# Three attention layers: the shared bank's uses placed by a table, scores and the values' copy separated

## What was changed

A layer can now give a table `place`: for each round of a batch and each of the three slots, which uses of M stand there. The three layers give one. The register layer's fourth register step moves into the next batch ("last_reg"). The values (front 2) become "late": the first scores of a batch wait for queries and keys alone, the value products (and the register values) for the values. The register queries are made ahead of the maxima of their round.

```diff
+    def placed(name, n, b, kept):
+        if name[0] == "front":
+            return [("front", b + 1, name[1])] if b + 1 < B else []
+        if name[0] == "reg":
+            return [("reg", b, name[1])] if b < B else []
+        if name[0] == "last_reg":
+            return [("reg", b - 1, name[1])] if 1 <= b <= B else []
+        return [use for use in kept if use[0] == name[0]]
...
-        slots.append([uses[2::3], uses[0::3], uses[1::3]])
+        if place is None:
+            slots.append([uses[2::3], uses[0::3], uses[1::3]])
+        else:
+            kept = [use for use in uses if use[0] not in ("front", "reg")]
+            slots.append([[use for name in place[r][s] for use in placed(name, n, b, kept)] for s in range(3)])
...
-    def wait_front(eng, b):
+    def wait_front(eng, b, only_late=False):
         for who in "va":
-            taken = [("front", b, k) for k in range(len(front)) if front[k][0] == who and not made(b, k)]
+            taken = [("front", b, k) for k in range(len(front))
+                     if front[k][0] == who and not made(b, k) and (k in late) == only_late]
...
             def values(w):
+                if r == 0 and late:
+                    wait_front(pe, b, only_late=True)
...
                     elif step == 2:
                         wait_freed(pe, ("reg", b, 1))
+                        wait_front(pe, b, only_late=True)
...
                 if n < NR:
+                    if reg is not None and n % R == 0:
+                        reg_queries(n // R)
                     for u in range(2 if FILLS == 4 else 4):
                         maxima(n, u)
-                    if reg is not None and n % R == 0:
-                        reg_queries(n // R)
...
 # register layer
-                         ... wp, 2, mask=mask, reg=reg)
+                         ... wp, 2, mask=mask, reg=reg, late=(2,),
+                         place=[[[("last_reg", 3)], [("reg", 0)], []],
+                                [[("front", 0)], [("spread",)], []],
+                                [[("reg", 1)], [("project",)], [("front", 1)]],
+                                [[("front", 2)], [("reg", 2)], []]])
...
 # masked layer
+                         late=(2,), place=[[[("front", 1)], [("project",)], [("front", 0)]],
+                                           [[("spread",)], [("front", 2)], []]])
...
 # position layer
+                             late=(2,),
+                             place=[[[("front", 2)], [("front", 1)], [("front", 0), ("project",)]]])
```

More of the change, by code:

```diff
@@ L561, in attention_stream @@
                      stack=None,
-                     divide=False, made=lambda b, k: False):
+                     divide=False, made=lambda b, k: False, place=None, late=()):
     nc = g.nc
@@ L735, in scores @@
                     wait_front(pe, b)
+                    if b == 0 and late:
+                        wait_front(pe, 0, only_late=True)
                     if n_loads:
@@ L1291, in register_attention_layer @@
         attention_stream(g, ctx, "ra", 16, 16, groups, N, front, (0, 2, 3), q_of, k_of, lambda h, c, b: vz[:, b % 2, c, 32 * h:32 * h + 32], pair_slot,
-                         project(Wp, KD), add_to_stream(g, bias), wp, 2, mask=mask, reg=reg)
+                         project(Wp, KD), add_to_stream(g, bias), wp, 2, mask=mask, reg=reg, late=(2,),
+                         place=[[[("last_reg", 3)], [("reg", 0)], []],
+                                [[("front", 0)], [("spread",)], []],
+                                [[("reg", 1)], [("project",)], [("front", 1)]],
+                                [[("front", 2)], [("reg", 2)], []]])
 def project(W, chunks):
@@ L2314, in masked_attention_layer @@
                          lambda h: (h // 4, (h % 4) * DH, DH, True, True),
-                         product, add_to_stream(g, bo), wl, 7, mask=mask, load=load, n_loads=1, load_after=load_after)
+                         product, add_to_stream(g, bo), wl, 7, mask=mask, load=load, n_loads=1, load_after=load_after,
+                         late=(2,), place=[[[("front", 1)], [("project",)], [("front", 0)]],
+                                           [[("spread",)], [("front", 2)], []]])
 def position_attention_layer(g, out):
@@ L2416, in position_attention_layer @@
                              lambda h: (h // 2, (h % 2) * DH, DH, True, True),
-                             project(Wo, KD), finish, wl, 7, mask=mask, own_keys=True, divide=True)
+                             project(Wo, KD), finish, wl, 7, mask=mask, own_keys=True, divide=True, late=(2,),
+                             place=[[[("front", 2)], [("front", 1)], [("front", 0), ("project",)]]])
         expert_layer(g, out, lambda prefetch, prepare: layer_norm_phase(g, "npa", src=Y, dst=g.XN, gain=gain, shift=shift,
```

## What the kernel has to compute

```python
logits = jnp.einsum('bqhd,bkhd->bhqk', q * scale, k)                # register layer, N = 256
l = jnp.where(key_mask[:, None, None, :], logits, -jnp.inf)
a = jax.nn.softmax(l, axis=-1)
x_c = jnp.einsum('bhqk,bkhd->bqhd', a, v)                           # for tok_mask = pos and ~pos
reg_out = (x_pos[:, :REG] + x_neg[:, :REG]) * 0.5
out = concat([reg_out, tok_out]) @ W_proj + b_proj
...
scores = jnp.einsum('nhld,nhmd->nhlm', q, k) / np.float32(np.sqrt(HD))   # position layer
attn = jax.nn.softmax(scores, axis=-1)
o = jnp.einsum('nhlm,nhmd->nhld', attn, v)
out = o @ ow.T + ob
```

## Where the time went without the edit

| what | before |
|---|---|
| median time | 2501.05 us |
| the profiled execution: time, span, granted clock | 2504.42 us, 2502.6 us, 0.946 |
| TensorE busy over the span | 2104.7 us, 84% |
| VectorE, ScalarE, GpSimd busy | 51%, 40%, 11% |
| register layer, 155 to 424 us: TensorE, VectorE, ScalarE busy; clock | 220.47, 167.13, 162.29 us; 0.98 |
| masked layer, 1902 to 2084 us | 161.48, 92.38, 81.10 us; 1.00 |
| position layer, 2121 to 2225 us | 83.20, 51.71, 33.29 us; 0.97 |
| one product of 8 matmuls 128x256 (a front of 256 features, a projection) | 1.99 us |
| register layer, VectorE: copy of the queries; of the values (three instructions); two maxima | 1.41; 1.5; 1.28 us |
| masked layer: GpSimd's input to the spread ready, after the end of the scores of the round | some 0.6 us |
| position layer, VectorE: copy of the queries | 0.88 us |

### Its profile

One profiled execution on the slowest core, in us unless ns is written; L12 is line 12 of the kernel. 1 busy time (PEld: TensorE's weight loads), 2 busy tenths in 40 slices (PEclk: granted clock), 3 DMA queues, 4 the chain that ended last, 5 costly groups with the idle time before them and its releaser, 6 DMA issues. The chain is left out here.

```text
span 2502.6 us, 38309 instructions
## 1 busy us (share of the span) xinstructions
PE 2104.7 (84%) x14693; PEld 1560.5 (62%) x14693; DVE 1269.5 (51%) x2527; ACT 1006.7 (40%) x2844; POOL 273.0 (11%) x357
## 2 busy tenths in 40 slices
PE   6868788799997689689999999969998987874884
PEld 4545555566665479656666666557876766653673
DVE  5446665688886244445544445654435445451003
ACT  3235555577776145223333333442223443332212
POOL 0100000122121424200000000040001000002004
PEclk8979999999999899899999999989999999996986
DMA  3000000112122622330000000010011000021432
GB/s 124 18 1 1 1 1 14 48 36 55 40 51 68 229 69 72 100 128 9 9 9 9 1 9 1 1 30 1 1 49 43 18 9 20 1 87 69 163 99 72
DMA packets 87873, 110.53 MB, mean 44 GB/s; under 512 B 18088, under 2 KB 71344, under 8 KB 86800
## 3 DMA queue, kind: packets, MB, share of 16 engines
q1 hardware_dynamic: 82752, 94.52, 12.3%
q0 software_dynamic: 4944, 13.57, 1.6%
HBM read 77.77 MB, written 22.95 MB: 40 GB/s over the span
## 5 line engine op out<-in xcount | busy, mean ns | idle before, releaser
L898 ACT ACTIVATE ca_prob<-bank,ca_nmax 128x512 f32<-128x512 f32 x256 | 174.0, 690 | 74.7 <-DVE ca_nmax L965 74.7
L898 ACT ACTIVATE na_prob<-bank,na_nmax 128x257 f32<-128x257 f32 x256 | 118.0, 474 | 206.6 <-DVE na_nmax L965 206.6
L965 DVE TENSOR_REDUCE ca_nmax<-bank 128x1 f32<-128x512 f32 x256 | 163.9, 682 | 41.6 <-PE bank L755 41.6
L898 ACT ACTIVATE ra_prob<-bank,ra_nmax 128x256 f32<-128x256 f32 x256 | 118.2, 482 | 105.6 <-DVE ra_nmax L965 105.6
L769 PE MATMUL bank<-cst,ca_prob 128*128 128x128 f32 x1024 | 141.9, 280 | 6.8 <-DVE ca_pT L971 5.2
L769 PEld LDWEIGHTS bank<-cst,ca_prob 128*128 128x128 f32 x1024 | 112.2, 142 | 52.7 <-issue 44.4
L965 DVE TENSOR_REDUCE na_nmax<-bank 128x1 f32<-128x257 f32 x256 | 90.8, 417 | 82.6 <-PE bank L755 82.6
L2116 PE MATMUL bank<-sf_h,sf_W 128*128 128x512 f32 x512 | 120.4, 395 | 0.3 <-DVE sf_h L2188 0.3
L2010 PE MATMUL bank<-na_Wkv,na_cxT 128*128 128x512 f32 x256 | 115.4, 595 | 0.0
L2116 PEld LDWEIGHTS bank<-sf_h,sf_W 128*128 128x128 f32 x512 | 95.8, 187 | 24.3 <-DVE sf_h L2188 1.0
L2159 ACT ACTIVATE ln_sq<-bank,sf_sc 128x512 f32<-128x512 f32 x64 | 43.8, 690 | 130.3 <-PE bank L2116 119.9
(11 more groups left out here) (464 smaller groups left out, 4627.6 us busy)
## 6 DMA issues: line engine op xcount, KB each, us to landing
xl_w<-in_L_ffn_w SPq DMA_DIRECT2D x16, 1024.0 KB, 7.5
rf_sent<-rf_w SPq DMA_DIRECT2D x13, 390.0 KB, 6.2
rf_xin<-rf_sent SPq DMA_DIRECT2D x39, 128.0 KB
dp_cx<-in_ctx_tok SPq DMA_DIRECT2D x4, 1024.0 KB, 14.4
ca_v<-in_ctx_values SPq DMA_DIRECT2D x8, 512.0 KB, 4.7
rf_W<-in_L_ffn_w SPq DMA_DIRECT2D x8, 512.0 KB
rf_rows<-rf_back SPq DMA_DIRECT2D x8, 512.0 KB
na_Wkv<-in_L_xattn_Wkv SPq DMA_DIRECT2D x1, 4096.0 KB, 16.1
```

The source lines that it names most:

```text
L898: e = act.activation(prob[:, n % 2, u, hh * keys:(hh + 1) * keys], S[u][:, hh * keys:(hh + 1) * keys], ACT.Exp, bias=nmax[:, n % 2, u, hh: ...
L965: v.tensor_reduce(nmax[:, n % 2, u], S[u][:, 0:W].rearrange("p (h k) -> p h k", h=per), AX.X, ALU.max, negate=True).then_inc(maxed, 1)
```

## Expected

TensorE was taken to bound all three layers, its idle time coming mostly from one shared bank. Gains of 18, 14 and 11 us sum to 43; 7 taken off gives 2465 us, range 2448 to 2482.

## Timing with the edit

New time over old: 0.9781, so faster.

The kernel takes 2446.82 us (median of four, 2445.87 to 2451.76) where the kernel before takes 2502.32 us (2494.54 to 2507.6): a ratio of 0.9781, 95% interval [0.9764, 0.9799]. It is 55.5 us faster.

The account below looks back on a forecast made before the run.

Parts of the forecast that it names:

- the 7 us taken off at the end: Whole kernel: 7 us off the 43 us sum, as a denser TensorE may get less clock and in-order engines hand on delays.
- What bounds the layers: All three layers: TensorE, busy 220 of 269 us (register), 161 of 182 (masked), 83 of 104 (position); its idle time can be won.
- 2.3 kept per batch, 18 us: Register layer: four waits of TensorE, 4.7 us a batch, go; part comes back; 2.3 kept per batch, 18 us.
- what comes back: Register layer: round 0, without its 2 us query product, is held some 1.1 us; later rounds carry more before the second maxima.
- The masked layer, 14 us: Masked layer: two waits go, 2.6 us a batch; spread waits about 0.7 for GpSimd; 1.9 kept, eight batches, 14 us.
- The position layer, 11 us: Position layer: 3.4 us a round of waits go, 1 us new for the projection; 2.3 kept in five rounds, 11 us.
- The way to end slower: Two register rounds: vector copies (1.4 us each) before the second maxima hold scores, 22 us; about 2523 us; chance of slower 0.03.

## Review

### Why the prediction was right in its mechanism and too low in its sum

The main cause, shown: TensorE stood idle because consecutive products share one bank and each waits until the one before is copied out, and because the scores waited for a copy of the values that they do not read. In the register layer four such waits, 36.0 us, are gone. Putting scores, transposes or value products between such pairs, and separating the scores from the values, took 30.7 us out of the register layer (276.3 to 245.6 us, and 245.7 with that layer alone changed), 11.6 out of the masked and 11.3 out of the position layer. The new order does most of it: with the tables (and VectorE's earlier register queries) kept and the scores still waiting for the values, the three layers are 44.3 us shorter (29.4 + 3.7 + 11.2); letting the scores go ahead of the values' copy adds 9.3 us, 7.9 of them in the masked layer; the 1.3 in the register layer are busy time of TensorE and not waiting.

The Trainium skill, PSUM — Partial Sum Buffer, in the section "PSUM bank collisions raise a hardware error", has two engines on one bank and quadrant at once as an error; by that rule a product must wait for the copy out of its bank or take another bank. No run here shows such a collision.

The forecast was 2465 us with a range of 2448 to 2482 and a gain of 36 us; the kernel took 2446.82 us, 55.5 less than before and just under the range. Most of the 19.5 us between the two gains is the register layer (12.7) and the 7 us taken off at the end. Point by point:

- *What bounds the layers* (TensorE, with the win in its idle time): right. Idle time fell by 28.8, 10.6 and 7.6 us, 47.0 of the 53.6 us.
- *The register layer, "2.3 kept per batch, 18 us"*: this is the step that failed, as a size: the kept part is 30.7 us, 3.8 a batch. What was to be removed was right (the scores' wait for the values and three waits in the shared bank, 4.7 a batch or 37.6 us forecast; 36.0 us over the layer measured), and so was what comes back (2.4 a batch or 19 us forecast; 16.1 us measured), though it is made up otherwise: the projection now waits 7.4 us for the second register step's copy, which was not named, and the exponentials hold the scores for 5.8 us more, where 1.1 a batch had been put down to the first round. Left out of the sum were three smaller waits that the new order also ends, 10.3 us (transposes behind ScalarE's copies 5.2, the projection behind the keys' copy 3.3, the values' product behind the last register step 1.8), and 1.9 us of TensorE's busy time (225.3 to 223.4, clock 0.98 to 0.99); some 0.7 of these only left the stretch, as taken from the layer's first scores on the busy time falls by 1.2 (226.6 to 225.4) and the length by 30.8 all the same. With the queries' product alone put back at the end of the batch's first round the layer took 10.5 us more, and 3.6 us of the transposes' waits were back with it; with the second register step alone put back behind the spread, 2.2 us of them were.
- *The masked layer, 14 us*: 11.6 measured. Both old waits went as forecast, the scores' for the values (9.2 us) and the values' product's behind the spread (7.1 us). The new wait of the spread for GpSimd's copy, forecast at about 0.7 us a batch, came at 0.75, 6.0 us in eight. What was too high is the count: the sum took eight batches where the old waits stood seven and six times. 9.2 + 7.1 - 6.0 = 10.3 us, beside 10.6 us less idle time. The forecast's own 1.9 us in eight batches would be 15.2, not 14.
- *The position layer, 11 us* of waiting saved: 11.3 measured, but only 7.6 us of it are idle time. The other 3.7 us are busy time, 88.0 to 84.3 us, at a clock of 0.97 before and 1.00 after. That the number fits is luck. The wait of the projection for the queries' copy came as forecast, 3.9 us in four rounds.
- *Seven microseconds off for a lower clock and for delays handed on*: wrong in its first half, as the denser layers were granted the same clock or a higher one. The second half no run took by itself; in the register layer 30.2 us fewer waits left 28.8 us less idle time.
- *The way to end slower*, scores held up by vector copies that stand before the second maxima: transposes wait 2.2 us more for VectorE's copy and scores 5.8 us more for exponentials, far below the 22 us that this case was given.

With 30.7 for 18, and nothing taken off, the forecast's own sum would be 56 us; that the masked layer's 14 for 11.6 is still in it makes part of that fit. The medians differ by 55.5, the traces by 52.6; the 2.9 us between are not explained, and lie inside the spread of the runs before (2494.54 to 2507.6).

### What to carry to other kernels

Where several products share one accumulation bank, list for each pair of neighbours what frees the bank and how long that takes, and put independent work of at least that length between them. Then walk through the whole new round once more, since each move also ends smaller waits and may only carry a wait to the next neighbour, as that of the second register step (7.4 us new for 7 to 8 us old). Letting a consumer skip a wait pays only where the producer stands right before it: 7.9 us in the masked layer, 0.1 and 1.3 us in the two layers where the table had already put the values' product early, and there without any wait saved. And in a kernel whose untouched stretches differ by several microseconds between executions, compare the changed stretch between two fixed instructions: the register layer with the new order took 245.6 and 245.7 us in two kernels, while single executions of the kernel before lay up to 18 us apart (2495.45 to 2513.45). Look at the clock of that stretch too, since the position layer, its code unchanged, took 99.3 us at a clock of 1.00 and 101.2 at 0.98.

### What the hardware showed that was not expected

In the position layer a denser TensorE got more clock. Before, it stood idle for 2.37 us before the values' product in four rounds, and behind two of these gaps its matmuls slowed down. The timeline before, TensorE (start, length, and the idle time before it in brackets):

```profile
2170.97 1.99 PE L1300 MATMUL bank<-pa_outT,pa_Wo 128*128 128x256 f32 x8
2175.33 2.77 PE L2385 MATMUL bank<-pa_W,XN 128*128 128x256 f32 x8 [2.37 <-DVE pa_Y L2404]
2178.03 1.94 PE L793 MATMUL bank<-pa_pT,pa_v 128*64 128x128 f32 x16
...
2206.78 3.49 PE L2385 MATMUL bank<-pa_W,XN 128*128 128x256 f32 x8 [2.37 <-DVE pa_Y L2404]
```

and the busy time of TensorE with the granted clock in stretches of 2 us there:

```profile
2171.00:2173.00 2.00, 1.96 (x8) 1.00 0.00 0
2173.00:2175.00 2.00, 0.00 (x0) 1.00 0.00 0
2175.00:2177.00 2.00, 1.67 (x6) 0.85 0.00 0
2177.00:2179.00 2.00, 2.00 (x13) 0.50 0.00 0
2179.00:2181.00 2.00, 2.00 (x15) 0.80 0.00 0
...
2207.00:2209.00 2.00, 2.00 (x6) 0.53 0.00 0
```

The same eight matmuls take 2.77 and 3.49 instead of 1.99 us, and the sixteen behind them 1.94 and 1.24 instead of 1.09. These are 3.3 of the 3.7 us of busy time that the layer lost by the change. From 2177 to 2179 the granted clock is 0.50, the lower of the two levels, 1.2 GHz, while TensorE is busy all the time; what lies before it is the idle gap. Behind the other two gaps of 2.37 us the eight matmuls took 1.99 us, so the length of the gap alone does not decide. The three traces with the old order have twelve such gaps, and behind seven of them these matmuls took 2.49 us or more. After the change the projection and the values' product have the next scores between them, these gaps are gone, and the layer runs at 1.00. In the traces with the new position table the layer's clock was 1.00 four times and 0.98 once; in the three with the old order it was 0.97, 0.95 and 0.97. The Trainium skill, TensorE: Matmul & The Clock Gate, in the section "What's actually happening", has a monitor set the clock by how busy the array has been recently. By that rule idle gaps can cost twice, and the traces agree, with 3.7 us of busy time saved beside 7.6 us of idle time. No run changed the gaps by themselves.
